# Attention in front of an expert layer: masks inside the score matmuls, scores two chunks at a time, and a new order of the halves

## What was changed

The mask matmuls are gone. The 64 idle rows of the stationary keys hold a mask for 128 keys against 64 queries, and the same rows of the moving queries hold a repeated identity of 64, so that one pass gives scores and mask; blocks on the diagonal go in pieces of 64 queries, and the keys stand in three versions per layer (without mask and with two masks, or with three masks), loaded by one DMA that reads the same rows three times. Keys and queries have one buffer per group instead of two per item; the read-back for a group waits for that group's scores in the half before. Layer 0 has 5 chunks of 1024 columns per group, layer 1 has 3, and TensorE issues two chunks before the values' products that are due. The probabilities lie in one buffer ordered by head. A half of layer 0 has 20 steps and one of layer 1 has 12; layer 1 runs four items behind layer 0; parts, turns, projections and tails have new places in both kinds. The input is loaded straight into the hidden-state ring, the tail's first normalisation moves from VectorE to ScalarE, and the first expert's raw weights share memory with the queries and are loaded after the last scores.

```diff
-for _name, _n in (("ident", P), ("before", P), ("ones", P), ("mask0", P), ("mask1", P + WIN),
+for _name, _n in (("ident", P), ("before", P), ("ones", P), ("maskB0", P), ("maskA", P), ("maskB1", P), ("maskC", P),
...
+ITEMS = ([(0, b) for b in range(4)] + [x for b in range(4, B) for x in ((1, b - 4), (0, b))]
+         + [(1, b) for b in range(B - 4, B)])
...
+PW, HALFP = 1408, 704
+
+
+CPG = (5, 3)
+LAST = ((1, 3, 4, 4), (1, 1, 2, 2))
+BANKS0 = [(kt, j) for kt in range(TT) for j in range(kt, TT)]
+AT0 = (0, 512, 896, 1152)
...
+WIDE = dict(norm=(1, 3, 4, 6), parts=(1, 2, 4), split=(2, 3, 5), out=(4, 6), turn=7, turned=8,
+            project=(9, 11, 13, 15), rope=(10, 12, 14, 16), qk=(18, 19), x=15)
+NARROW = dict(norm=(2, 4, 2, 4), parts=(0, 0, 1), split=(1, 1, 2), turn=2, turned=3,
+              project=(4, 5, 6, 7), rope=(5, 6, 7, 8), out=(9, 10), qk=(10, 10), x=-1)
+ENDING = dict(NARROW, out=(2, 4))
+XLOADS = {-1: 2, 0: 3, 1: 4, 3: 5, 5: 6, 7: 7}
...
-        QS = [sb(f"QS{n}", [P, 2, HPG * S], F32R) for n in range(2)]
-        KS = [sb(f"KS{n}", [P, KVH, S], F32R) for n in range(2)]
+        QS = A["QS"]
+        KS = sb("KS", [P, KVH, 5, S], F32R)
         VA = [sb(f"VA{n}", [P, TT, KVH, 2 * HD]) for n in range(VRING)]
-        probs = sb("probs", [P, 4, 1024])
+        probs = sb("probs", [P, HPG, PW])
...
             def restack(k):
 
                 r = k % 2
                 if k >= 2:
-                    for n in two:
-                        sp.wait_ge(k_stacked[r][n], 16 * (k // 2))
                     for g in range(KVH):
-                        sp.wait_ge(q_stacked[r][g], 16 * (k // 2))
+                        sp.wait_ge(k_stacked[g], 16 * (k - 1))
+                        sp.wait_ge(q_stacked[g], 16 * (k - 1))
...
+            def load_stacks(k, g):
+
+
+                r, row, first = k % 2, 64 * (g % 2), 2 * ITEMS[k][0]
+                if k > 0:
+                    sp.wait_ge(scored, CHUNK0[k - 1] + CPG[ITEMS[k - 1][0]] * (g + 1))
+                sp.wait_ge(unstacked[2], 32 * (k + 1))
+                ks = k_stack[r][g]
+                sp.dma_start(KS[row:row + 64, g, first:first + 3, :].bitcast(F32),
+                             bass.AP(ks.tensor, ks.offset, [[S, 4 * HD], [0, 3], [1, S]])).then_inc(k_stacked[g], 16)
+                sp.wait_ge(unstacked[g // 2], 32 * (k + 1))
+                q = q_stack[r][g // 2, 0, 0, HPG * (g % 2)]
+                sp.dma_start(QS[row:row + 64, g, :].bitcast(F32),
+                             bass.AP(q.tensor, q.offset, [[2 * HPG * S, 2 * HD], [0, 2], [1, HPG * S]])
+                             ).then_inc(q_stacked[g], 16)
...
+                    if s == 0 and 0 < k < NK:
+                        load_stacks(k, KVH - 1)
+                    if s == 0 and k == NK:
+                        sp.wait_ge(scored, CHUNK0[NK])
+                        for q in range(NQ):
+                            load_quarter(sp, A, dram, 0, q)
...
+                    if 0 <= k < NK - 1:
+                        for g in range(KVH - 1):
+                            if s == max(CPG[ITEMS[k][0]] * (g + 1) + 1, at["split"][2]):
+                                load_stacks(k + 1, g)
...
+            for g in range(KVH):
+                row, at = 64 - 64 * (g % 2), CONST["maskB0"][0]
+                pool.wait_ge(setup_g, VRING + 2 * g)
+                nc.gpsimd.memset(KS[row:row + 64, g, 0, :].bitcast(F32), 0.0).then_inc(setup_g, 1)
+                pool.wait_ge(pads_set, 3)
+                pool.wait_ge(setup_g, VRING + 2 * g + 1)
+                nc.gpsimd.tensor_copy(KS[row:row + 64, g, 1:, :].rearrange("p v (t k) -> p v t k", t=TT),
+                                      spread(const[row:row + 64, at:at + 1], [[P, 4], [0, TT], [1, P]])
+                                      ).then_inc(setup_g, 1)
...
+            def block_of(k, g, out, at, stride, kt, off, version):
+
+
+                q = QS[:, g, kt * P + off:kt * P + off + 1]
+                return mm(spread(out[:, at:at + 1], [[stride, HPG], [1, 64]]), KS[:, g, version, kt * P:(kt + 1) * P],
+                          spread(q, [[S, HPG], [1, 64]]), start=True, stop=True)
+
+            def full_tile(k, g, out, kt, j):
+
+
+                q = QS[:, g, j * P:j * P + 1]
+                return mm(out, KS[:, g, 0, kt * P:(kt + 1) * P], spread(q, [[S, HPG], [1, P]]),
+                          start=True, stop=True)
+
+            def score_chunk(k, i):
+                l, c = ITEMS[k][0], CHUNK0[k] + i
+                g, i = divmod(i, CPG[l])
+                if i == 0:
+                    if k == 0:
+                        pe.wait_ge(setup_a, g + 1)
+                        pe.wait_ge(setup_g, VRING + 2 * g + 2)
+                    pe.wait_ge(k_stacked[g], 16 * (k + 1))
+                    pe.wait_ge(q_stacked[g], 16 * (k + 1))
+                if c >= 2:
+                    pe.wait_ge(exped, c - 1)
+                bank = [SC[c % 2][:, 512 * n:512 * (n + 1)] for n in two]
+                if l == 0:
+                    for n in two:
+                        kt, j = BANKS0[2 * i + n]
+                        if j > kt:
+                            last = full_tile(k, g, bank[n], kt, j)
+                        else:
+                            block_of(k, g, bank[n], 0, P, kt, 0, 2)
+                            last = block_of(k, g, bank[n], 64, P, kt, 64, 1)
+                elif i == 0:
+                    block_of(k, g, bank[0], 0, P, 0, 0, 2)
+                    block_of(k, g, bank[0], 64, P, 0, 64, 3)
+                    block_of(k, g, bank[1], 64, P, 1, 0, 2)
+                    last = block_of(k, g, bank[1], 0, P, 1, 64, 3)
+                elif i == 1:
+                    block_of(k, g, bank[0], 0, P, 0, 128, 4)
+                    block_of(k, g, bank[0], 64, P, 1, 128, 4)
+                    block_of(k, g, bank[1], 0, P, 2, 0, 2)
+                    last = block_of(k, g, bank[1], 64, P, 2, 64, 3)
+                else:
+                    block_of(k, g, bank[0], 0, P, 3, 0, 2)
+                    block_of(k, g, bank[0], 64, P, 3, 64, 3)
+                    last = block_of(k, g, bank[1], 0, 64, 2, 128, 4)
...
-                    for j in range(0, nh, per):
-                        out = spread(sc[:, 512 * (j // per):512 * (j // per) + 1], [[w, per], [1, w]])
-                        q = QS[r][:, g // 2, (h0 + j) * S + kt * P:(h0 + j) * S + kt * P + 1]
-                        mm(out, KS[r][:, g, kt * P:(kt + 1) * P], spread(q, [[S, per], [1, w]]),
-                           start=True, stop=False)
-                    for j in range(0, nh, per):
-                        out = spread(sc[:, 512 * (j // per):512 * (j // per) + 1], [[w, per], [1, mw]])
-                        last = mm(out, ident_b[:, :], spread(mask_b[l][:, 0:1], [[0, per], [1, mw]]),
-                                  start=False, stop=True)
-                    last.then_inc(scored, 1)
...
-                    mm(OP[:, :], zeros_b[:, :], spread(ones_b[:, 0:1], [[0, S]]), start=True, stop=False)
-                for n, (_, h0, nh, per) in mine:
-                    for j in range(nh):
-                        h = h0 + j
-                        at = 512 * (j // per) + w * (j % per)
-                        last = mm(OP[32 * h:32 * h + 32, kt * P:kt * P + w], VA[k % VRING][:, kt, g, :],
-                                  probs[:, (CHUNK0[k] + n) % 4, at:at + w], start=(kt == 0 and l == 0),
-                                  stop=(kt == TT - 1), tile_position=(0, 32 * h))
+                    for h in range(HPG):
+                        mm(OP[32 * h:32 * h + 32, :], zeros_b[:, :], spread(ones_b[:, 0:1], [[0, S]]),
+                           start=True, stop=False, tile_position=(0, 32 * h))
...
+                    if s == 0 and 0 < k < NK and ITEMS[k][0] > ITEMS[k - 1][0]:
+                        pv_unit(*units.pop(0))
+                    if 0 <= k < NK and s % 2 == 0:
+                        score_chunk(k, s)
+                        score_chunk(k, s + 1)
+                    for i, g, kt in units:
+                        pv_unit(i, g, kt)
...
-                for n, (kt, h0, nh, per) in chunks_of(l, u):
-                    c = CHUNK0[k] + n
-                    act.wait_ge(scored, c + 1)
-                    if c >= 4:
-                        act.wait_ge(pv_done, unit_of_chunk(c - 4) + 1)
-                    cols = per * width(l, kt)
-                    nb = nh // per
-                    nc.scalar.activation(spread(probs[:, c % 4, 0:1], [[512, nb], [1, cols]]),
-                                         spread(SC[c % 2][:, 0:1], [[512, nb], [1, cols]]),
-                                         ACT.Exp, scale=SCALE).then_inc(exped, 1)
+            act.wait_ge(A["const_in"], 16)
+            for g in range(KVH):
+                row = 64 - 64 * (g % 2)
+                nc.scalar.activation(QS[row:row + 64, g, :].rearrange("p (n i) -> p n i", i=64),
```

(168 more changed lines are left out.)

310 lines of the change are left out of this document (143 added, 167 removed).

## What the kernel has to compute

```python
def sdpa(q, k, v, mask):                      # 16 heads of 16, 4 of keys and values
    scores = jnp.einsum('bhqd,bhkd->bhqk', q, k) / np.sqrt(HD).astype(np.float32)
    scores = jnp.where(mask, scores, jnp.float32(-1e+30))
    probs = jax.nn.softmax(scores, axis=-1)
    return jnp.einsum('bhqk,bhkd->bhqd', probs, v)
...
causal = i[:, None] >= i[None, :]             # layer 0
mask = (diff >= 0) & (diff < WIN)             # layer 1, WIN = 64
...
x = x + _layernorm(attention(_layernorm(x)))
x = x + _layernorm(experts(_layernorm(x)))
```

## The kernel as it stood

| | |
|---|---|
| measured, median of 3 | 1417.77 us (1416.51 to 1418.86) |
| the profiled execution, its time | 1419.16 us |
| its span | 1417.4 us |
| TensorE matmuls, busy | 1240.1 us (87%) |
| TensorE weight loads, busy | 954.4 us (67%) |
| VectorE, busy | 876.0 us (62%) |
| ScalarE, busy | 591.8 us (42%) |
| GpSimd, busy | 238.4 us (17%) |
| granted TensorE clock, mean | 0.947 |

### Profiler output for the unedited kernel

The page is one execution under the profiler, slowest core; times in us unless marked ns, Lnnn a source line. Parts: engine busy times, 40 slices in busy tenths (PEclk is TensorE's granted clock), DMA queues, the critical chain, the costliest instruction groups (busy, mean ns, idle before and its releaser), DMA issues. The chain is left out here.

```text
span 1417.4 us, 30555 instructions
## 1 busy us (share of the span) xinstructions
PE 1240.1 (87%) x9706; PEld 954.4 (67%) x9707; DVE 876.0 (62%) x2495; ACT 591.8 (42%) x1185; POOL 238.4 (17%) x213
## 2 busy tenths in 40 slices
PE   3699999898989999878509999999999999999970
PEld 2345555555545455544309999999999999999960
DVE  5445464757666565765436576676767666657646
ACT  2366656465655556443112242323332324224215
POOL 2000000020203021022220111111111111121220
PEclk9799999999999999999659999999999999999995
DMA  3554546556464555553483331414141414241226
GB/s 81 140 130 118 134 120 149 134 137 155 119 145 124 126 137 147 150 139 101 145 286 116 75 77 30 119 30 119 30 119 30 119 30 119 34 109 35 40 24 237
DMA packets 97484, 156.14 MB, mean 110 GB/s; under 512 B 9456, under 2 KB 73712, under 8 KB 93296
## 3 DMA queue, kind: packets, MB, share of 16 engines
q1 hardware_dynamic: 82800, 132.85, 34.8%
q0 software_dynamic: 13440, 17.97, 7.4%
q10 hardware_dynamic: 1152, 4.19, 0.8%
HBM read 95.82 MB, written 59.16 MB: 109 GB/s over the span
## 5 line engine op out<-in xcount | busy, mean ns | idle before, releaser
L1256 PE MATMUL HB<-hx,hi 128*128 128x256 f32 x1152 | 326.1, 283 | 2.5 <-DVE lx L1375 2.5
L1256 PE MATMUL HB<-lx,hi 128*128 128x256 f32 x1152 | 322.4, 280 | 0.0
L1256 PE MATMUL HB<-hx,lo 128*128 128x256 f32 x1152 | 322.3, 280 | 0.0
L741 ACT ACTIVATE probs<-SC 128x768 f32<-128x768 f32 (+1 forms) x320 | 257.3, 830 | 137.2 <-PE SC L600 135.6
L1344 ACT ACTIVATE gate_s<-HB 128x256 f32<-128x256 f32 x288 | 107.7, 381 | 347.0 <-PE HB L1256 341.6
L596 PE MATMUL SC<-QS,KS 128*128 128x384 f32 (+1 forms) x576 | 210.5, 444 | 15.7 <-DMA QS<-q_stack 9.8
L1256 PEld LDWEIGHTS HB<-hx,hi 128*128 128x128 f32 x1152 | 219.0, 190 | 2.9 <-DVE lo L1361 2.9
L1256 PEld LDWEIGHTS HB<-lx,hi 128*128 128x128 f32 x1152 | 217.4, 189 | 0.0
L1256 PEld LDWEIGHTS HB<-hx,lo 128*128 128x128 f32 x1152 | 217.3, 189 | 0.0
L1406 DVE TENSOR_TENSOR prod<-gate_s,HB 128x256 f32<-128x256 f32 x288 | 120.8, 419 | 155.9 <-ACT gate_s L1344 112.0
L1218 POOL DMA_INDIRECT ys<-ysb,dest_u x72 | 113.9, 1582 | 542.0 <-ACT ysb L1328 515.3
(11 more groups left out here) (157 smaller groups left out, 1565.1 us busy)
## 6 DMA issues: line engine op xcount, KB each, us to landing
QS<-q_stack SPq DMA_DIRECT2D x64, 512.0 KB, 10.0
raw_w<-in_w SPq DMA_DIRECT2D x96, 256.0 KB, 3.4
q_stack<-hl_q SPq DMA_DIRECT2D x64, 256.0 KB
xg<-xs SPq DMA_DIRECT2D x38, 260.0 KB, 2.8
k_stack<-hl_k SPq DMA_DIRECT2D x32, 256.0 KB
KS<-k_stack SPq DMA_DIRECT2D x32, 256.0 KB, 7.5
ys<-pads SPq DMA_DIRECT2D x1, 4352.0 KB, 15.5
Xin<-in_x SPq DMA_DIRECT2D x8, 512.0 KB, 12.7
```

Of the source, the lines that this page charges most:

```text
L741: nc.scalar.activation(spread(probs[:, c % 4, 0:1], [[512, nb], [1, cols]]), spread(SC[c % 2][:, 0:1], [[512, nb], [1, cols]]), ACT.Exp, s ...
L1256: last = mm(out, w[:, a, c], x[:, s, a, :], start=(a == 0 and p == 0), stop=(a == DH - 1 and p == 2))
```

## Timing with the edit

The edit saved 4.9% of the run time.

The kernel after takes 1348.97 us, median of four runs (1347.16 to 1351.9), against 1418.32 us before (with one run more than in the first table): a ratio of 0.9508, 95% interval 0.9489 to 0.9527, so 69 us less. The profiled execution has a span of 1345.4 us.

The account below looks back on a forecast made before the run. TensorE was taken to set the pace in attention, from about 60 to 690 us. Masks removed (119 us) less scores added (18 us) gave net about 100 us, two thirds of it (68 us) reaching the end: 1,350 us, range 1,315 to 1,395.

Parts of the forecast that it names:

- the mask group's busy time over its count: Attention, TensorE: 105.7 us busy over 513 mask matmuls is 0.206 us each; removing all 576 saves 119 us.
- this is no artefact of overlap: Mask matmuls in attention: two start at 640.00, the next matmul at 640.43, so each really takes 0.215 us.
- The prediction's sum: TensorE in attention: 119 us of mask matmuls removed, 18 us of score matmuls added, net about 100 us less work.
- The added score matmuls: Halved diagonal blocks in both layers make 224 more score matmuls, at an estimated fixed 0.08 us each: 18 us added.
- Two thirds: Share of the net TensorE saving in attention expected to reach the end: 68 us.
- net 100 us of TensorE work: Attention: about 100 us less TensorE work after removing masks and adding score matmuls; not all reaches the end.
- two chunks at once would make scores wait: Attention: two score chunks go out together, and the chunk after them waits for an exponential of about 0.81 us.
- The way to a slower kernel: 15 halves wait 7.6 us each for 1 MB more keys: 115 us added, about 1,433 us; chance of slower 0.09.

## Afterwards

### Why the prediction was right in its time and wrong in its reasons

**Measured cause.** The kernel gained 69 us, all in the score stage (its first to its last score matmul, 71.9 us shorter), for the most part from two things of about the same size: the mask matmuls went, and the products with the values stand in fewer, longer runs. Taking only the 576 mask matmuls out of the kernel before shortened the stage by 29.3 us (619.9 to 590.6, one execution), and putting as many back into the kernel after cost 27 us (32.5 in the stage). Letting only the products run in pairs of units in the kernel before, masks and all and with a deeper ring of probabilities, took 31 us off the time (1418.27 to 1387.2, ratio 0.9784) and 29.5 off the stage. The change does the second without naming it: by its code the products of a half stand in 10 runs (layer 0) or 6 (layer 1), and one more where layer 1 follows layer 0, instead of 16 in each: 133 instead of 256 in all, against 128 with pairs. Together the two parts make 58.8 of the 71.9 us of the stage. With masks and long runs in both, the kernel after is only 9.9 us ahead in the stage (580.5 us with the mask matmuls put back, against 590.4 for the kernel before in pairs), so little is left for the rest of the change. That long runs do in the kernel after what they did in the kernel before is inferred from this and from the group's busy time (141.3 us in the stage, 161.0 before); no run put short runs into the kernel after.

**The masks were mis-sized.** The prediction took the mask group's busy time over its count, 0.206 us, times 576: 119 us. Measured, a mask matmul was worth 0.051 us of the stage (29.3 over 576). The step that failed is "this is no artefact of overlap", which rested on the next matmul's starting 0.215 us later. That showed when the next matmul started, and not that it could have started earlier. Without masks TensorE was busy 63.8 us less, and of that 34.4 came back as idle time (about 8 us of either are matmuls of zeros whose records that trace lacks): the waits of products, and of the zeros ahead of them, for exponentials rose from 29.6 to 50.1 us. The halves of layer 0 fell from 39.2 us to about 36, but in the halves of layer 1 with a tail nothing was gained at all. Such a half in the kernel before, with masks:

```profile
407.60:447.20 39.60, 34.69 (x279) 20.01 (x271) 30.98 (x103) 18.97 (x39) 5.80 (x7) 1.00 0.48 124
```

and without them:

```profile
387.90:427.70 39.80, 31.49 (x249) 19.60 (x244) 30.92 (x103) 19.51 (x39) 5.78 (x7) 0.96 0.48 124
```

**The products' runs were not in the sum.** The prediction's sum has no term for the products with the values. But 8 of 192 columns alone take 0.46 us from start to start in the kernel before (189.32 to the scores at 189.78), and 16 in a row 0.76 in the kernel after (360.79 to the output projection at 361.55), 0.38 for each 8:

```profile
189.32 0.53 PE L619 MATMUL OP<-probs,VA 128*32 128x192 f32 x8
189.78 0.49 PE L596 MATMUL SC<-QS,KS 128*128 128x512 f32 x1
...
360.79 0.82 PE L683 MATMUL OP<-probs,VA 128*32 128x192 f32 x16
361.55 1.99 PE L704 MATMUL PR<-WO,OT 128*128 128x256 f32 x8
```

With pairs in the kernel before, so with 128 runs fewer, the group was busy 22.2 us less, 0.17 us for each run. By the lesson of the masks, that is not yet its worth on the path. From start to start, two runs of 8 take 0.92 us, one of 16 takes 0.76 (0.79 with pairs in the kernel before, at 178.56 us). So a run less saves 0.13 to 0.16 us, by this estimate 17 to 20 us for 128 runs; the stage fell by 29.5. The cost of a run covers about two thirds of it. What gives the rest, perhaps that later products wait less for exponentials (1.3 us in place of 29.6), is not shown. The products use TensorE as four tiles of 128 by 32, the matmuls around them as one of 128 by 128. The Trainium skill says under "TensorEngine Tiling (Array Packing)", Key Properties, that changing the tiling mode drains TensorE. That a short run costs more agrees with it in kind; no run here separates a drain from other costs of a short run.

**The added score matmuls did not show.** The prediction added 18 us for 224 more score matmuls, at an estimated 0.08 us each that no row or run shows. The scores' two groups are busy 122.7 and 77.8 us in the stage of the kernel after, together 200.5 at most, against 210.5 before; what the 224 cost on the path was not tried.

**Two thirds was a guess that came out.** The prediction put the saving at "net 100 us of TensorE work" and let two thirds of it, 68 us, reach the end. The 100 look right beside the 96.1 us of busy time that went, but these are made up of masks and products, and the two thirds stand for no measured loss; that the time came out within 1 us of 1,350 is luck. That two chunks at once would make scores wait was right: with one chunk at a time the kernel after is 10.2 us faster (1338.75 us). A hole that the prediction didn't see costs about 6 us: the third input's load was queued behind all read-backs of the first item, and TensorE stood still for 10.2 us; with the load earlier the kernel took 1343.1 us.

**The way to a slower kernel came only in small.** The prediction feared that 15 halves would wait for the three copies of the keys, 115 us in all. The DMA share did rise from 0.52 to 0.75 in the stage. Waits of the scores in the kernel after (for what; us, times, longest):

```profile
PE SC L616 <- issue: 9.9, 6, 2.7
PE SC L616 <- DMA QS<-q_stack: 6.9, 1, 6.9
```

The one before the first item is there in the kernel before too (9.8 us). The six put down to "issue" are at the starts of six later halves, and each ends 0.09 us after a read-back of queries lands. So read-backs hold up six halves by 9.9 us together, where the kernel before had no such wait.

**What stays open.** 13 us of the stage (71.9 less 58.8) are neither masks nor runs, if these two add up. Two chunks at once and the late input lose 10 and 6 us, so the other parts of the change together gain more than that rest. The tails' new places are among them and were not tried in the kernel after. In the kernel before they gave nothing alone: tails moved to the long halves cost 10 us (1430.56 against 1420.62), and tail steps further apart cost 15 (1432.83 against 1418.27).

### What to carry to other kernels

The busy time of a group of matmuls is not what its removal gives: ask what the engine would wait for next, and price the removal by that, stage by stage. Where matmuls of different tile shapes alternate, count the runs as well as the columns, and try longer runs of the same shape before removing work; here products in pairs, with a deeper ring behind them, gave as much as removing 576 matmuls. When two traces are compared, see first that both hold the same records: here some 30 that one trace lacks moved their waits to another group. A load that a statistics step waits for belongs ahead of bulk read-backs on the same queue, when the exponentials stand behind that step.

### What the runs showed of the hardware that was not expected

A run of eight products with the values cost about 0.17 us of its group's busy time above the same products in a longer run (161.0 to 138.8 us over 128 runs), and 0.13 to 0.16 us from start to start (twice 0.46 against 0.76 or 0.79 for one run of 16). TensorE's granted clock was 0.98 on average in the stage before and 0.94 after, where TensorE is idle more. In the hole from 65.6 us, where TensorE stood still behind the late input, it was 0.50 from 70 to 76 us (1.2 GHz, the lower of the two levels), and it was still 0.54 on average from 76 to 82 us, while TensorE was busy throughout. The Trainium skill says under "Trainium Kernel Development and Optimization", Performance Expectations, that matmul busy time is a bad measure of how close a kernel is to its limit, because matmuls are pipelined. That fits this case, in which 119 us of a group's busy time were worth 29. Three windows of the kernel after show the clock around the hole:

```profile
65.00:70.00 5.00, 0.63 (x8) 0.39 (x4) 0.00 (x0) 0.00 (x0) 0.00 (x0) 0.78 0.97 154
...
70.00:76.00 6.00, 0.13 (x1) 0.14 (x1) 3.46 (x13) 1.60 (x4) 0.00 (x0) 0.50 0.06 15
...
76.00:82.00 6.00, 6.00 (x33) 4.21 (x34) 3.64 (x9) 3.59 (x7) 0.00 (x0) 0.54 0.36 102
```
